# Second attention of a fused network: projections of queries and keys as two-part fp32r products over 128 stacked rows

## What was changed

Queries and keys are projected from x in two parts: `x_parts` holds the rounded x in rows 0 to 63 and the rest in rows 64 to 127, and the weights, repeated on both halves, are split into `w_hi` and `w_lo`; a chunk is one residue j and two products, both in fp32r, that add up in PSUM. The bias is added where the chunk is copied. A head has 9 chunks of 352 query columns and 6 of 272 key columns (15 instead of 11), spread with the two diagonals over the 52 units in 17 places instead of 13. VectorE splits x and the first head's weights, GpSimd the weights of each later head, at the start of its loop. `xqkv` keeps only the part of x that the values need.

```diff
-CH = 152
 UT = 4
-KW = 3 * CH
-Q_PARTS = [("q", at, min(CH, 2 * GI - at)) for at in range(0, 2 * GI, CH)]
-K_PARTS = [("k", at, NG // 4) for at in range(0, NG, NG // 4)]
+KW = 456
+QL, KL = 2 * GI, NG
+QW1, KW1 = QL // 3, KL // 2
+XQ, XK, XV = 0, 2 * NG, 3 * NG
+Q_PARTS = [("q", j, at, QW1) for at in range(0, QL, QW1) for j in range(3)]
+K_PARTS = [("k", j, at, KW1) for at in range(0, KL, KW1) for j in range(3)]
 NCHUNKS = len(Q_PARTS) + len(K_PARTS)
 CHUNKS_0 = Q_PARTS + K_PARTS
-CHUNKS = [Q_PARTS[0], Q_PARTS[1], K_PARTS[0], Q_PARTS[2], Q_PARTS[3], K_PARTS[1],
-          Q_PARTS[4], Q_PARTS[5], K_PARTS[2], Q_PARTS[6], K_PARTS[3]]
+CHUNKS = [Q_PARTS[0], K_PARTS[0], Q_PARTS[1], Q_PARTS[2], K_PARTS[1], Q_PARTS[3], K_PARTS[2], Q_PARTS[4],
+          Q_PARTS[5], K_PARTS[3], Q_PARTS[6], K_PARTS[4], Q_PARTS[7], Q_PARTS[8], K_PARTS[5]]
 DIAG = ((0, 7), (7, RT))
+SPECIALS = NCHUNKS + len(DIAG)
...
-        row_of, wh = later["x_row_of"], later["w_qk"]
+        row_of, b_qk = later["x_row_of"], later["b_qk"]
+        w_all = later["w_qk"]
+        w_hi, w_lo = sb("w_hi", [P, 2, 3, P], F32R), sb("w_lo", [P, 2, 3, P], F32R)
+        b_q = sb("b_q", [P, H1, 3])
+        x_parts = sb("x_parts", [P, 3 * NG], F32R)
         bd_parts = sb("bd_parts", [1, 3, E1 * C], BF16)
-        yq = sb("yq", [P, 2, 3, 2 * GI])
-        yk = sb("yk", [P, 2, 3, NG])
+        yq = sb("yq", [P, 2, 3, QL])
+        yk = sb("yk", [P, 2, 3, KL])
         prod = sb("prod", [C, 3, NG])
 
-        stackq = sb("stackq", [P, 2, 2, 3 * 2 * GI], F32R)
-        stackk = sb("stackk", [P, 2, 3 * NG], F32R)
+        stackq = sb("stackq", [P, 2, 2, 3 * QL], F32R)
+        stackk = sb("stackk", [P, 2, 3 * KL], F32R)
...
+        split_groups = sum(t0 * P < XV for t0, _ in groups)
+        split_cols = lambda g: (groups[g][0] * P, min(groups[g][1] * P, XV))
...
-        ITEMS = []
-        for t in range(RT):
-            ITEMS += [("unit", t * UT), ("unit", t * UT + 1), SPECIAL[t], ("unit", t * UT + 2), ("unit", t * UT + 3)]
+        ITEMS, taken = [], 0
+        for n in range(RT * UT):
+            ITEMS.append(("unit", n))
+            while taken < SPECIALS and (taken + 1) * RT * UT <= (n + 2) * SPECIALS:
+                ITEMS.append(SPECIAL[taken])
+                taken += 1
...
+        x_col = lambda c: (XK if c[0] == "k" else XQ) + c[2]
+        last_col = lambda c: x_col(CHUNKS_0[c]) + CHUNKS_0[c][3]
+        places = lambda u: [(at, min(KW, 3 * QL - at)) for at in range(2 * u * KW, min(2 * (u + 1) * KW, 3 * QL), KW)]
+        block_of = lambda w, u: pb[0:w, 2 * u:2 * u + 2, 0:KW] if len(places(u)) == 2 else pb[0:w, 2 * u, 0:places(u)[0][1]]
...
                 def chunk(G, n, bank):
-                    kind, at, w = order(G)[n]
-                    col = at + (kind == "k") * 2 * NG
-                    for part in range(3):
-                        last = pe.matmul(pb[:, bank, part * w:(part + 1) * w], wh[:, G, part, :],
-                                         xqkv[:, col:col + w], start=True, stop=True)
-                    last.then_inc(pj_full, 1)
+                    kind, j, at, w = order(G)[n]
+                    col = x_col(order(G)[n])
+                    wait(pe, w_split, 2 * G)
+                    pe.matmul(pb[:, bank, 0:w], w_hi[:, G % 2, j, :], x_parts[:, col:col + w], start=True, stop=False)
+                    pe.matmul(pb[:, bank, 0:w], w_lo[:, G % 2, j, :], x_parts[:, col:col + w], start=False, stop=True).then_inc(pj_full, 1)
...
                     for q in range(2):
-                        rows = stackq[:, buf, q, :].rearrange("p (j n) -> p j n", j=3)
                         for half, (at, n_q) in enumerate(places(u)):
-                            last = pe.matmul(pb[0:w, 2 * u + half, 0:3 * n_q], stackk[:, buf, t * P:t * P + w], rows[:, :, at:at + n_q],
+                            last = pe.matmul(pb[0:w, 2 * u + half, 0:n_q], stackk[:, buf, t * P:t * P + w], stackq[:, buf, q, at:at + n_q],
                                              start=(q == 0), stop=(q == 1))
...
+                    wait(pe, x_split, min(g - 1, split_groups))
                     for t in range(t0, t1):
                         last = pe.transpose(pb[0:C, 6 + g % 2, (t - t0) * P:(t - t0 + 1) * P], xg[:, t, :], ident[:])
                     last.then_inc(x_turned, 1)
                     while c < NCHUNKS and last_col(c) <= t0 * P:
-                        pe.wait_ge(x_ready, g)
+                        pe.wait_ge(w_first, 2)
+                        pe.wait_ge(x_split, g)
                         if c > 1:
                             await_part(pe, 0, c - 2)
                         chunk(0, c, c % 2)
                         c += 1
-                pe.wait_ge(x_ready, len(groups))
+                pe.wait_ge(x_split, split_groups)
                 for c in range(c, NCHUNKS):
                     await_part(pe, 0, c - 2)
                     chunk(0, c, c % 2)
+                pe.wait_ge(x_ready, len(groups))
...
                 def keys(G, n, bank):
-                    kind, at, w = order(G)[n]
+                    kind, j, at, w = order(G)[n]
                     if G > 1:
                         dve.wait_ge(prod_ready, G - 1)
                         dve.wait_ge(stacked, (G - 1) * NCHUNKS)
                     dve.wait_ge(pj_full, G * NCHUNKS + n + 1)
-                    dve.tensor_copy(part_of(yk, G, at, w), pb[:, bank, 0:3 * w].rearrange("p (j i) -> p j i", j=3)).then_inc(yk_ready, 1)
-
-                for n, (kind, at, w) in enumerate(CHUNKS_0):
+                    dve.tensor_scalar(part_of(yk, G, j, at, w), pb[:, bank, 0:w], b_qk[:, G, j:j + 1], None, ALU.add).then_inc(yk_ready, 1)
+
+                def lower_rows(g):
+                    c0, c1 = split_cols(g)
+                    dve.wait_ge(x_ready, g + 1)
+                    dve.tensor_tensor(x_parts[C:P, c0:c1], pb[0:C, 6 + g % 2, 0:c1 - c0], x_parts[0:C, c0:c1].bitcast(F32),
+                                      ALU.subtract).then_inc(x_split, 1)
+
+                dve.tensor_scalar(b_q[:], b_qk, float(C ** -0.5), None, ALU.mult).then_inc(b_ready, 1)
+                dve.tensor_copy(w_hi[:, 0], w_all[:, 0]).then_inc(w_first, 1)
+                dve.wait_ge(w_first, 1)
+                dve.tensor_tensor(w_lo[:, 0], w_all[:, 0], w_hi[:, 0].bitcast(F32), ALU.subtract).then_inc(w_first, 1)
...
+                g = 0
+                for n, (kind, j, at, w) in enumerate(CHUNKS_0):
+                    while g < split_groups and last_col(n) > split_cols(g)[0]:
+                        lower_rows(g)
+                        g += 1
                     if kind == "k":
                         keys(0, n, n % 2)
...
                     else:
-                        whole = part_of(yk, 0, at, w)
-                        first = second = stackk[:, 0, :].rearrange("p (j n) -> p j n", j=3)[:, :, at:at + w]
+                        whole = part_of(yk, 0, j, at, w)
+                        first = second = stackk[:, 0, col:col + w]
                         lanes = slice(C, P)
                     dve.tensor_copy(first, whole).then_inc(higher_ready, 1)
                     dve.wait_ge(higher_ready, n + 1)
+                def weights(G):
+                    wait(pool, pj_full, (G - 1) * NCHUNKS)
+                    pool.tensor_copy(w_hi[:, G % 2], w_all[:, G]).then_inc(w_split, 1)
+                    pool.wait_ge(w_split, 2 * G - 1)
+                    pool.tensor_tensor(w_lo[:, G % 2], w_all[:, G], w_hi[:, G % 2].bitcast(F32), ALU.subtract).then_inc(w_split, 1)
...
                 def higher(G, n):
-                    kind, at, w = order(G)[n]
+                    kind, j, at, w = order(G)[n]
+                    col = flat_of(order(G)[n])
                     whole, stack = (yq, stackq[:, G % 2, 0, :]) if kind == "q" else (yk, stackk[:, G % 2, :])
                     pool.wait_ge(stacked, G * NCHUNKS + n)
                     await_part(pool, G, n)
-                    pool.tensor_copy(stack.rearrange("p (j n) -> p j n", j=3)[:, :, at:at + w], part_of(whole, G, at, w)).then_inc(higher_ready, 1)
+                    pool.tensor_copy(stack[:, col:col + w], part_of(whole, G, j, at, w)).then_inc(higher_ready, 1)
...
                 for G in range(H1):
+                    if G + 1 < H1:
+                        weights(G + 1)
                     if G >= 2:
                         pool.wait_ge(s_full, (G - 1) * UH)
                     if G:
...
                 def queries(G, n, bank):
-                    kind, at, w = order(G)[n]
+                    kind, j, at, w = order(G)[n]
                     if G > 1:
                         act.wait_ge(prod_ready, G - 1)
                         act.wait_ge(stacked, (G - 1) * NCHUNKS)
                     act.wait_ge(pj_full, G * NCHUNKS + n + 1)
-                    act.activation(part_of(yq, G, at, w), pb[:, bank, 0:3 * w].rearrange("p (j i) -> p j i", j=3), ACT.Copy,
```

(66 more changed lines are left out.)

## What the kernel has to compute

```python
def _L1_attn_ref(x, Wqkv, bqkv, W0, b0):
    b, n, d = x.shape                      # 4, 3168, 64
    h = Wqkv.shape[1] // (3 * d)           # 8 heads
    qkv = x @ Wqkv + bqkv
    q, k, v = jnp.reshape(qkv, (3, b, n, d, h))
    score = jnp.einsum('bnqh,btqh->bnth', q, k) * d ** (-0.5)
    attn = jax.nn.softmax(score, axis=1)
    av = jnp.einsum('bnnh,bnqh->bnqh', attn, v)
    return av.reshape(b, n, d * h) @ W0 + b0
```

## Baseline

| | before |
|---|---|
| median of 3 runs | 1598.91 us |
| lowest, highest | 1591.91, 1636.19 us |
| span of the profiled execution, slowest core | 1585.2 us |
| span of the 8 cores in that execution | 1538.5 to 1585.2 us |
| TensorE, weight loads, busy | 1406.7, 843.6 us |
| VectorE, ScalarE, GpSimd busy | 1199.8, 989.6, 452.6 us |

### Its profile

How to read it: one execution, slowest core, us unless ns; L and a number is a source line. 1 busy time by engine, 2 the same in 40 slices (tenths; PEclk the granted TensorE clock), 3 DMA queues, 4 the chain that set the end, 5 groups by cost and what they waited for, 6 DMA issues and landing times. The chain is left out here.

```text
span 1585.2 us, 33096 instructions; the slowest of 8 cores (1538.5 to 1585.2 us)
## 1 busy us (share of the span) xinstructions
PE 1406.7 (89%) x9919; PEld 843.6 (53%) x9919; DVE 1199.8 (76%) x2235; ACT 989.6 (62%) x1984; POOL 452.6 (29%) x467
## 2 busy tenths in 40 slices
PE   3999989558999999999999798559999999999958
PEld 3777756224434433333333454448888888887512
DVE  4777746579989999888755555259888999999844
ACT  3555556126656666677766334129999999999630
POOL 5778831530010000000000332534334444341112
PEclk9999979669999999999999799569999999999969
DMA  5000006971530000000000000000000000000000
GB/s 75 8 2 3 2 22 117 239 142 35 130 84 2 2 1 2 2 1 2 1 2 1 16 7 7 22 4 1 1 1 1 1 1 1 1 1 1 0 1 11
DMA packets 42743, 37.90 MB, mean 24 GB/s; under 512 B 33276, under 2 KB 38013, under 8 KB 42446
## 3 DMA queue, kind: packets, MB, share of 16 engines
q1 hardware_dynamic: 39646, 29.11, 9.1%
q0 software_dynamic: 2608, 6.67, 1.9%
q10 hardware_dynamic: 320, 0.00, 0.0%
HBM read 22.54 MB, written 13.22 MB: 23 GB/s over the span
## 5 line engine op out<-in xcount | busy, mean ns | idle before, releaser
L1012 DVE TENSOR_REDUCE t_mx<-t_ps 128x1 f32<-128x454 f32 (+1 forms) x721 | 422.8, 632 | 77.1 <-PE t_ps L812 64.1
L1136 ACT ACTIVATE rows<-t_ps 128x832 f32<-128x832 f32 (+7 forms) x550 | 334.5, 655 | 154.3 <-PE t_ps L831 148.0
L1620 DVE TENSOR_REDUCE nmx_all<-c_ps 128x1 f32<-128x912 f32 (+3 forms) x416 | 380.0, 974 | 33.5 <-PE c_ps L1539 32.0
L1708 ACT ACTIVATE c_ps<-c_ps,nmx_all 128x912 f32<-128x912 f32 (+3 forms) x416 | 372.6, 901 | 36.6 <-DVE nmx_all L1620 35.1
L1539 PE MATMUL c_ps<-c_stackq,c_stackk 128*128 128x456 f32 (+2 forms) x1456 | 363.1, 389 | 10.5 <-DVE c_stackk L1613 6.3
L1539 PEld LDWEIGHTS c_ps<-c_stackq,c_stackk 128*128 128x128 f32 (+1 forms) x1456 | 256.1, 190 | 83.2 <-issue 60.2
L812 PE MATMUL t_ps<-Ks,Qs 96*128 96x454 bf16 (+1 forms) x700 | 249.4, 370 | 38.2 <-DVE t_mx L1012 22.9
L831 PE MATMUL t_ps<-Qs,Ks 99*128 99x416 bf16 (+7 forms) x1100 | 228.7, 291 | 8.1 <-ACT rows L1136 4.4
L843 PE MATMUL t_ps<-rows,V 128*17 128x416 f32 (+6 forms) x2200 | 192.4, 420 | 0.5 <-ACT rows L1136 0.3
L812 PEld LDWEIGHTS t_ps<-Ks,Qs 96*128 96x128 bf16 x700 | 64.8, 97 | 175.9 <-issue 159.7
L831 PEld LDWEIGHTS t_ps<-Qs,Ks 99*128 99x128 bf16 (+1 forms) x1100 | 97.6, 100 | 108.7 <-issue 62.8
(11 more groups left out here) (255 smaller groups left out, 1717.4 us busy)
## 6 DMA issues: line engine op xcount, KB each, us to landing
Ks<-k_parts SPq DMA_DIRECT2D x18, 396.0 KB, 13.3
k_parts<-XH SPq DMA_DIRECT2D x9, 288.0 KB
h_rows<-rows SPq DMA_DIRECT2D x2, 896.0 KB, 8.7
v_rows<-V SPq DMA_DIRECT2D x2, 850.0 KB, 30.8
h_rows<-rows SPq DMA_DIRECT2D x2, 768.0 KB
XH<-in_w_qk SPq DMA_DIRECT2D x1, 1536.0 KB
Qs<-q_parts SPq DMA_DIRECT2D x6, 208.0 KB, 7.2
XH<-in_x SPq DMA_DIRECT2D x3, 378.0 KB, 5.5
```

The costliest lines, as they stand in the source:

```text
L1012: dve.tensor_reduce(mx[:, t % 2, h, k:k + 1], pb[:, 5 + n % RING, 0:min(KU, N - k * KU)], AX.X, ALU.max, negate=True).then_inc(mu_free, 1)
L1136: act.activation(prob[0:m, s % 2, 2 * pair:2 * pair + 2, 0:w], scored[:, :, 0:w], ACT.Exp).then_inc(p_full, 1)
L1620: dve.tensor_reduce(nmx_all[0:w, G, n:n + 1], block_of(w, n % UT), AX.XY if len(places(n % UT)) == 2 else AX.X, ALU.max, negate=True).then ...
L1708: act.activation(scores, scores, ACT.Exp, bias=nmx_all[0:w, G, n:n + 1], accum_out=es_all[0:w, G, n:n + 1]).then_inc(exp_done, 1)
```

## Measured

Change in run time: +0.94%.

| | before | after |
|---|---|---|
| median of 20 runs | 1591.70 us | 1604.26 us |
| lowest, highest | 1583.07, 1702.07 us | 1597.82, 1626.44 us |
| the profiled execution's time | | 1604.37 us |
| its span, slowest core | 1585.2 us | 1602.7 us |
| TensorE, weight loads, busy | 1406.7, 843.6 us | 1371.2, 800.8 us |

The ratio of after to before is 1.0094, with a 95% interval of 1.0071 to 1.0117: the kernel became slower by 0.9%, about 15 us. The ratio and its interval leave disturbed runs out, the medians do not.

What follows compares the result with a forecast made beforehand. ScalarE was taken to bound the second attention's score stage, with at most 32.8 us to give back. Copies +1.4, weights' wait +7, lighter chunks -5, VectorE's splits +3: about +6 us, less some 3 for the clock: 1602 us, range 1584 to 1617.

Steps and rivals of the forecast that it cites:

- The copies: Second attention's heads: 9 query copies for 7, 6 key copies for 4, 0.2 us more per engine a head, +1.4 us.
- TensorE will wait for the split weights, 7 us: At a head's first chunk: GpSimd's split ends late, TensorE waits 1.5 to 2 us, 1.2 us lost per head, six times.
- The alternative named beside the forecast: In the heads: four units in flight hide the weights' wait, lighter chunks remove half of ScalarE's waits, 1583 us.
- Lighter chunks give back 0.7 us a head, 5 us: Projection chunks in the heads: two cheaper products each give back about 0.7 us a head, 5 us.
- TensorE would have some 3 us less to do a head: Projection chunks: 15 light ones take 3 us less of TensorE per head than 11 did, seven times, mostly slack.
- ScalarE is the engine nearest to full: Second attention's score stage: ScalarE waited only 32.8 us for VectorE in 415 us, so cheaper matmuls give back at most that.
- 3 us more before the heads: Before the heads: VectorE gets four more subtractions of x and more, smaller splits, 3 us.
- Less some 3 us if the clock rises with less work: First heads: TensorE's clock, granted below 1, may rise with less work, taking some 3 us off.

## Looking back

### Why the predicted total came near while its terms were wrong

The kernel became slower by 0.94% (0.71 to 1.17), 1604.26 us in the median for a predicted 1602 and a range of 1584 to 1617. That the total came so near was in part luck. The forecast started from 1598.91 us, the median of three runs of the kernel before, and added 3 us; the median of its twenty runs is 1591.70, and the change cost about 15 us. A starting point 7 us too high covered a change forecast 12 us too small. Its largest term, a wait for split weights, did not occur, and the largest loss, of some 17 us, was put at 1.4.

**The main cause.** The head's projections were cut into 15 chunks instead of 11, three units of work apart instead of four, and all go through one bank. TensorE may be four units ahead of ScalarE's exponentials. A chunk can be written only when the chunk before it has been copied out. Where that is a query chunk ScalarE copies it, in its own order, behind the exponential of the unit after which that chunk was placed. In the kernel before, TensorE had no idle time ahead of the chunks in the heads. After, it comes to a chunk while the copy of the one before still stands behind an exponential, and waits up to 0.7 us with all units behind it (27.2 us in 49 waits); the time that ScalarE waits for maxima grows from 32.8 to 39.3 us.

Three runs show it. With the cutting alone, in the old fp32 products, the head period was 55.36 us, against 53.06 before and 55.42 after. With only ScalarE's query copies moved one unit forward in the kernel after, the waits for them were gone, the period was 53.51 and the time 1590.55 us, that of the kernel before. The same move in the kernel before made the period longer (54.40), so it takes away something that the change had brought. That the number of copies is not the cause is shown by the kernel after with the copies moved forward and without biases: 15 chunks, and a period of 52.74. No run changed the distance between chunks by itself, so it is read from the timeline and the kernel's order, and not shown by a run, that three units instead of four are what brings TensorE there too early.

PSUM in the Trainium skill ("PSUM — Partial Sum Buffer", section "Engine vs sequencer instructions") says that the queues of ScalarE, VectorE and GpSimd are strictly first in, first out. The trace agrees: the copy of a chunk whose second product was over at 1301.20 us started at 1303.55, when the exponential ahead of it was over.

**The copies** were forecast at 0.2 us more a head, for two more fixed costs, and the bias in them for nothing. That term was mis-sized. A query copy of 352 columns with the bias takes 562 ns, as long as one of 456 columns without it (560), so that the nine of a head take 5.1 us of ScalarE's time where seven took 3.9. Without the bias such a copy takes 473 ns, and the key copy falls from 493 to 431. With the biases left out of the copies the period fell by 0.75 us a head, about 5 us in all. The page "ScalarE: Activation LUTs" of the Trainium skill, section "What ACT_TABLE_LOAD costs", gives about 93 ns for each operand that is a column of per-partition values; the 89 ns measured here agree.

**"TensorE will wait for the split weights, 7 us"** is the step that failed. The cost of the split was right (3.70 us for the product ahead of it, then a cast of 0.50 and a subtraction of 1.01), and it did come after the first chunk. But GpSimd's loop prepares a head while TensorE scores the one before, so its weights are for the chunks of a head later. The trace shows the chunk at 1294.67 and the cast at 1295.57, and no wait of TensorE for a weights' split on any of the eight cores. The error was to take two loops with the same counter as if they ran at the same time. The alternative named beside the forecast, a hidden weights' wait and 1583 us, had the hidden wait right; what made the kernel slower, TensorE's wait for the query copies, was in neither.

**"Lighter chunks give back 0.7 us a head, 5 us"** holds for the 15 chunks: without biases the period is 55.36 with the fp32 products and 54.67 with the new ones, 0.7 us apart. That TensorE would have some 3 us less to do a head was about right as well: busy 317.5 us in six heads before and 301.0 after, 2.7 us less each. With 11 chunks the new products gave 0.2 us (53.06 to 52.89). There they have 152 columns, start 0.11 us apart and save little: TensorE's busy time fell by about 1 us a head.

**"ScalarE is the engine nearest to full", so cheaper products can give back 32.8 us at most,** leaves out TensorE. In the last six heads of the kernel before (1114 to 1433 us, core 0) TensorE was busy 317.5 of 319 us and ScalarE 304.1, and the heads at a granted clock of 0.96 to 0.97 took 54.6 us instead of 53.1, longer by about as much as the clock was lower. So TensorE's time did bear on the period there, though a busy time of TensorE is in part modelled.

**"3 us more before the heads"** was about right: 43.4 us in the mean after, 40.1 before, on the slower die of either profile.

**"Less some 3 us if the clock rises with less work"** stays open. In the one profile of each kernel, the clock was lower, the first head left aside, in seven heads on three of before's eight cores, which cost its slowest core 5.5 us (381.6 for 376.1), and in none after. But the kernel before with the early copies, which has the same products as before, had none either, and the kernel with the new products in 11 chunks had some on three cores. So less work of TensorE is not shown to be the reason.

Together, in the seven intervals of the heads on cores at full clock: the cutting in fp32 +16.6 us, the cheaper products -4.2, the bias in the copies +5.2, which is 17.6 in all. With 3 us more ahead of the heads and 3 less behind them that is about 18 us, within the interval of the measured 15 (11 to 19).

### What to carry to other kernels

Where work is slipped between the items of a pipeline through a single buffer, count two distances: how many items the producer is ahead, and how many lie between two uses of the buffer. If the reader's place in its own queue falls behind the point that the producer has reached, the producer stops, and every item behind it. Here moving the read one place forward was worth 1.9 us a head, and the cheaper products 0.7. When a wait on another engine is forecast from two loops, write down for one iteration which data each handles at that time. And where the forecast is an absolute time, judge it by the change that it forecasts too, since an error in the starting point can hide one in the change.

### What the runs showed of the hardware that was not expected

- A bias from a per-partition column costs ScalarE 89 ns a copy (562 for 473 ns, 352 columns from PSUM, Identity with the bias for Copy), and VectorE 62 ns (493 for 431 ns, 272 columns, tensor_scalar for tensor_copy).
- The same order of copies that saved 1.9 us a head in one kernel cost 1.3 us in its neighbour (53.06 to 54.40), where the two differ in how the chunks are cut, multiplied, placed and given their bias.
- Products of fewer columns did not come faster in proportion. Two fp32r products of 352 columns took 0.32 us from the first to the next unit's first product (1300.72 to 1301.04, in the kernel after); six of 152 columns took 0.69 us (1239.13 to 1239.82, with after's products in 11 chunks), 0.11 us each where the wider ones took 0.16, with 43% of the columns.
- ScalarE and VectorE were each busy 92 to 94% of the heads (395.4 and 385.3 of 420 us after), and a wait of 0.7 us on TensorE, which had 39 us of idle time in the same stretch, still showed in the period: three engines in a ring have less slack than the idle time of one of them.
